# From batch 3 on, the softmax matrix is transposed in 32x32 blocks on VectorE and placed by a round trip through DRAM

## What was changed

- Batches 0 to 2 are transposed by TensorE as before, now 128 x 128 instead of 112 x 128 at a time. From batch 3 on, TensorE makes no transposes and VectorE no copy out of PSUM. Instead one VectorE instruction transposes the 128 x 384 probabilities in square blocks of 32 x 32 within SBUF, SyncE stores the result (192 KB) in a DRAM buffer, in order, and loads it again in 384-byte pieces to where `attend` reads it.
- The 112 queries of a batch are laid out as four groups of 28, each padded to 32. The weights of the score matmuls, the maxima, the exponentials and the normalising are then 128 rows high instead of 112. `attend` reads 112 columns still, as four runs of 28.
- The rows of the memory for `attend` are laid out on the host in the order that the round trip gives, from batch 3 on.
- VectorE transposes batch b+1 in iteration b. `attend` of batch b+1 is in iteration b+2. SyncE issues the store of the probabilities behind the memory loads of the iteration, the load of them behind the store of the iteration's output tile, and the load of the next rows of `x` after it.
- GpSimd zeroes the padding of the queries at the start.

```diff
+BY_PE = 3
...
+BLOCK = 32
+GROUPS = P // BLOCK
+ROWS = N // GROUPS
...
-        ident = sb("ident", [N, N])
+        ident = sb("ident", [P, P])
+        turned = sb("turned", [P, MT * P])
...
-        q_hi = sb("q_hi", [P, 2, KE, NG], F32R)
-        q_lo = sb("q_lo", [P, 2, KE, NG], F32R)
+        q_hi = sb("q_hi", [P, 2, KE, GROUP, GROUPS, BLOCK], F32R)
+        q_lo = sb("q_lo", [P, 2, KE, GROUP, GROUPS, BLOCK], F32R)
...
-        probsT = wq[:, :, :].rearrange("p k e -> p (k e)")[:, 0:2 * MT * N].rearrange("p (s n) -> p s n", s=2)
+        probsT = wq[:, :, :].rearrange("p k e -> p (k e)")[:, 0:2 * MT * P].rearrange("p (s n) -> p s n", s=2)
+        probsT_blocks = probsT.rearrange("p s (i t c) -> p s i t c", i=GROUPS, t=MT)
+        first_probsT = probsT.rearrange("p s (t i c) -> p s t i c", i=GROUPS, t=MT)
+        passed = nc.dram_tensor("passed", (2, GROUPS, P, MT * BLOCK), F32, kind="Internal").ap()
...
+        def q_rows(q, g, e):
+            return q[:, g % 2, e, :, :, 0:ROWS]
+
+        def by_rows(bank):
+            return bank[:, 0:NG].rearrange("p (j i c) -> p j i c", j=GROUP, i=GROUPS)
+
+        def turn(b):
+
+            return len(range(BY_PE + (b - BY_PE) % 2, b + 1, 2))
...
+            def put_probs(b):
+                sp.wait_ge(turned_ready, b - BY_PE + 1)
+                if b - BY_PE >= 2:
+                    sp.wait_ge(ld_probsT[b % 2], 16 * turn(b - 2))
+                sp.dma_start(passed[b % 2].rearrange("i q f -> (i q f)").rearrange("(p f) -> p f", p=P), turned[:, :])\
+                    .then_inc(put[b % 2], 16)
+
+            def load_probsT(b):
+                sp.wait_ge(put[b % 2], 16 * turn(b))
+                sp.wait_ge(aT_made, b - 1)
+                sp.dma_start(probsT[:, b % 2].rearrange("p (i f) -> p i f", i=GROUPS),
+                             passed[b % 2].rearrange("i q f -> q i f")).then_inc(ld_probsT[b % 2], 16)
...
+                if BY_PE <= b + 1 < B:
+                    put_probs(b + 1)
                 if gated_last is not None:
                     store(gated_last)
-                    if gated_last + XN < T:
-                        load_rows(gated_last + XN)
+                if BY_PE <= b + 1 < B:
+                    load_probsT(b + 1)
+                if gated_last is not None and gated_last + XN < T:
+                    load_rows(gated_last + XN)
...
-                rows = slice(j * N, (j + 1) * N)
+                if b == 0:
+                    pe.wait_ge(q_padded, 2)
                 pe.wait_ge(memT_hi_ready, b + 1)
                 if b:
                     pe.wait_ge(exp_made, b)
                 for e in range(KE):
                     cols = slice(e * M2, (e + 1) * M2)
                     pe.wait_ge(q_ready, KE * g + e + 1)
-                    pe.matmul(p_scores[0:N, 0:M2], q_hi[:, g % 2, e, rows], mem_t_hi[:, b % 2, cols],
+                    pe.matmul(p_scores[:, 0:M2], q_hi[:, g % 2, e, j], mem_t_hi[:, b % 2, cols],
                               start=(e == 0), stop=False)
-                    pe.matmul(p_scores[0:N, 0:M2], q_lo[:, g % 2, e, rows], mem_t_hi[:, b % 2, cols],
+                    pe.matmul(p_scores[:, 0:M2], q_lo[:, g % 2, e, j], mem_t_hi[:, b % 2, cols],
                               start=False, stop=False)
                 pe.wait_ge(memT_ready, b + 1)
                 for e in range(KE):
                     cols = slice(e * M2, (e + 1) * M2)
-                    mm = pe.matmul(p_scores[0:N, 0:M2], q_hi[:, g % 2, e, rows], mem_t_lo[:, b % 2, cols],
+                    mm = pe.matmul(p_scores[:, 0:M2], q_hi[:, g % 2, e, j], mem_t_lo[:, b % 2, cols],
                                    start=False, stop=(e == KE - 1))
                 mm.then_inc(scores_made, 1)
...
-                    mm = pe.transpose(p_probsT[:, t * N:(t + 1) * N], probs[0:N, b % 2, t * P:(t + 1) * P], ident[:, :])
+                    mm = pe.transpose(p_probsT[:, t * P:(t + 1) * P], probs[:, b % 2, t * P:(t + 1) * P], ident[:, :])
                 mm.then_inc(probsT_made, 1)
 
             def attend(b):
                 pe.wait_ge(ld_memN[b % GROUP], 16 * (b // GROUP + 1))
                 if b:
                     pe.wait_ge(aT_ready, b)
-                pe.wait_ge(probsT_ready, b + 1)
+                if b < BY_PE:
+                    pe.wait_ge(probsT_ready, b + 1)
+                else:
+                    pe.wait_ge(ld_probsT[b % 2], 16 * turn(b))
                 for e in range(KE):
                     for t in range(MT):
+                        p_t = (first_probsT[:, b % 2, t, :, 0:ROWS] if b < BY_PE
+                               else probsT_blocks[:, b % 2, :, t, 0:ROWS])
                         mm = pe.matmul(p_aT[:, e * N:(e + 1) * N],
                                        mem_n[:, b % GROUP, t * E + e * P:t * E + (e + 1) * P],
-                                       probsT[:, b % 2, t * N:(t + 1) * N], start=(t == 0), stop=(t == MT - 1))
+                                       p_t, start=(t == 0), stop=(t == MT - 1))
...
-                if b < B:
+                if b < BY_PE:
                     transpose_probs(b)
...
-                high(q_hi[:, g % 2, e], bank[:, 0:NG], q_hi_ready, SCORE_SCALE)
+                high(q_rows(q_hi, g, e), by_rows(bank), q_hi_ready, SCORE_SCALE)
 
             def exponentials(b):
                 act.wait_ge(max_made, b + 1)
-                if b >= 2:
+                if 2 <= b < BY_PE + 2:
                     act.wait_ge(probsT_made, b - 1)
-                nc.scalar.activation(probs[0:N, b % 2, 0:M], p_scores[0:N, 0:M], ACT.Exp,
-                                     bias=neg_max[0:N, b % GROUP:b % GROUP + 1],
-                                     accum_out=row_sum[0:N, b % GROUP:b % GROUP + 1]).then_inc(exp_made, 1)
+                elif b >= BY_PE + 2:
+                    act.wait_ge(turned_ready, b - BY_PE - 1)
+                nc.scalar.activation(probs[:, b % 2, 0:M], p_scores[:, 0:M], ACT.Exp,
+                                     bias=neg_max[:, b % GROUP:b % GROUP + 1],
+                                     accum_out=row_sum[:, b % GROUP:b % GROUP + 1]).then_inc(exp_made, 1)
...
+            def turn_probs(b):
+                dve.wait_ge(probs_ready, b + 1)
+                if b == BY_PE:
+                    dve.wait_ge(padded, 1)
+                    dve.wait_ge(q_padded, 2)
+                else:
+                    dve.wait_ge(put[(b - 1) % 2], 16 * turn(b - 1))
+                nc.vector.transpose(turned[:, :], probs[:, b % 2]).then_inc(turned_ready, 1)
 
             def read_probsT(b):
                 dve.wait_ge(probsT_made, b + 1)
                 if b >= 2:
                     dve.wait_ge(aT_made, b - 1)
-                nc.vector.tensor_copy(probsT[:, b % 2], p_probsT[:, 0:MT * N]).then_inc(probsT_ready, 1)
+                nc.vector.tensor_copy(probsT[:, b % 2], p_probsT[:, 0:MT * P]).then_inc(probsT_ready, 1)
...
                 if 1 < b < B - 2:
                     low_memory(b + 2)
+                if BY_PE <= b + 1 < B:
+                    turn_probs(b + 1)
                 if gated_last is not None:
                     output(gated_last)
...
+            spare = 2 * KE * GROUP * GROUPS * (BLOCK - ROWS)
+            nc.gpsimd.memset(turned[:, 0:spare], 0.0).then_inc(zeroed, 1)
+            pool.wait_ge(zeroed, 2)
+            for q in (q_hi, q_lo):
+                nc.gpsimd.tensor_copy(q[:, :, :, :, :, ROWS:].rearrange("p s e j i c -> p (s e j i) c"),
+                                      turned[:, 0:spare].rearrange("p (n c) -> p n c", c=BLOCK - ROWS)).then_inc(q_padded, 1)
...
-        "memN": lay(padded.reshape(B, MT, P, E).transpose(0, 2, 1, 3)).reshape(B, P, MT * E),
+        "memN": lay(np.concatenate([
+            padded[:BY_PE].reshape(BY_PE, MT, P, E).transpose(0, 2, 1, 3).reshape(BY_PE, P, MT * E),
+            padded[BY_PE:].reshape(B - BY_PE, GROUPS, MT, BLOCK, E).transpose(0, 3, 1, 2, 4).reshape(B - BY_PE, P, MT * E),
+        ])),
```

More of the change, by code:

```diff
@@ L138, in build @@
         probsT_made, probsT_ready = sem("probsT_made"), sem("probsT_ready")
+        q_padded, turned_ready = sem("q_padded"), sem("turned_ready")
+        put = [sem(f"put{s}") for s in (0, 1)]
+        ld_probsT = [sem(f"ld_probsT{s}") for s in (0, 1)]
         aT_made, aT_hi_ready, aT_ready = sem("aT_made"), sem("aT_hi_ready"), sem("aT_ready")
@@ L572, in low_q @@
                 dve.wait_ge(q_hi_ready, KE * g + e + 1)
-                nc.vector.scalar_tensor_tensor(out=q_lo[:, g % 2, e], in0=bank[:, 0:NG], scalar=SCORE_SCALE,
-                                               in1=f32(q_hi[:, g % 2, e]), op0=ALU.mult, op1=ALU.subtract)\
+                nc.vector.scalar_tensor_tensor(out=q_rows(q_lo, g, e), in0=by_rows(bank), scalar=SCORE_SCALE,
+                                               in1=f32(q_rows(q_hi, g, e)), op0=ALU.mult, op1=ALU.subtract)\
                     .then_inc(q_ready, 1)
@@ L578, in neg_row_max @@
                 dve.wait_ge(scores_made, b + 1)
```

(12 more changed lines are left out.)

## The program it belongs to

```python
memory_proj = einsum('bme,de->bmd', memory, W_mem)
scores = einsum('bnd,bmd->bnm', x, memory_proj) / sqrt(D)
attn = softmax(scores, axis=-1)
memory_context = einsum('bnm,bmd->bnd', attn, memory_proj)
gate = sigmoid(concat([x, memory_context]) @ W_gate.T + b_gate)
fused = x + gate * memory_context
out = fused * rsqrt(mean(fused ** 2) + EPS) * norm_w
```

## Where the time went without the edit

| what | value |
|---|---|
| time, median of 3 (lowest to highest) | 159.49 us (158.9 to 160.44) |
| the profiled execution: its own time, its span | 159.38 us, 157.3 us |
| TensorE matmul busy | 150.0 us, 95% |
| TensorE weight load busy | 131.2 us, 83% |
| VectorE, ScalarE, GpSimd busy | 98.1 us (62%), 66.4 us (42%), 44.8 us (28%) |
| mean granted TensorE clock | 0.991 |
| chain of work that ended last | TensorE 94%, VectorE 2%, ScalarE 1% |
| moved by DMA | 27.28 MB, mean 173 GB/s |
| DMA busy share, 0 to 35 us and 35 to 140 us | 0.93; 0.44, 0.44, 0.32 by 35 us stage |

### Profiler output for the unedited kernel

How to read it: one execution, slowest core, us unless ns; L and a number is a source line. 1 busy time by engine, 2 the same in 40 slices (tenths; PEclk the granted TensorE clock), 3 DMA queues, 4 the chain that set the end, 5 groups by cost and what they waited for, 6 DMA issues and landing times.

```text
span 157.3 us, 2314 instructions
## 1 busy us (share of the span) xinstructions
PE 150.0 (95%) x814; PEld 131.2 (83%) x814; DVE 98.1 (62%) x175; ACT 66.4 (42%) x143; POOL 44.8 (28%) x60
## 2 busy tenths in 40 slices
PE   7999999999999999999999999999999999999940
PEld 7888789889898888988989898989898989888830
DVE  0987999836766765773686717746565665444580
ACT  3787793425454254335514316404233342213341
POOL 1000008506636620560493105003131312222111
PEclk9999999999999999999999999999999999999996
DMA  4999999950337296433436453182453302210112
GB/s 147 390 413 405 418 395 394 417 211 6 100 114 219 75 317 243 165 100 109 139 113 199 174 165 95 72 279 88 134 192 105 133 0 73 69 67 18 48 67 69
DMA packets 11243, 27.28 MB, mean 173 GB/s; under 512 B 1248, under 2 KB 2528, under 8 KB 11232
## 3 DMA queue, kind: packets, MB, share of 16 engines
q1 hardware_dynamic: 10800, 26.55, 47.3%
q10 hardware_dynamic: 432, 0.59, 1.1%
HBM read 23.46 MB, written 3.67 MB: 173 GB/s over the span
## 4 chain that ended last, share of the span: by engine, by line
PE 94%; DVE 2%; ACT 1%; issue 1%; POOLq 0%; POOL 0%; DVEq 0%; ACTq 0%
PE p_aT L323 14%; PE p_logit L342 8%; PE p_logit L338 8%; PE p_logit L339 8%; PE p_logit L237 4%; PE p_logit L239 4%; PE p_logit L238 4%; PE p_ctx L238 4%; PE p_ctx L239 4%; PE p_ctx L237 4%; PE p_scores L297 4%; PE p_scores L304 3%; PE p_scores L299 3%; PE p_q L237 3%; PE p_q L238 3%; PE p_q L239 3%
## 5 line engine op out<-in xcount | busy, mean ns | idle before, releaser
L739 POOL TENSOR_TENSOR wg<-wg 128x512 f32<-128x512 f32 x12 | 15.3, 1274 | 46.7 <-DVE wg L607 46.7
L733 POOL TENSOR_TENSOR x_lo<-x_raw,x_hi 128x448 fp32r<-128x448 f32 x12 | 18.2, 1536 | 35.0 <-ACT x_hi L426 35.0
L471 ACT ACTIVATE wg<-wg 128x512 f32<-128x512 f32 x13 | 8.2, 632 | 38.9 <-DVE wg L602 38.9
L323 PE MATMUL p_aT<-wq,mem_n 128*128 128x112 f32 x192 | 24.0, 275 | 0.0
L338 PE MATMUL p_logit<-wg_hi,x_hi 128*128 128x512 f32 x56 | 23.3, 416 | 0.0
L323 PEld LDWEIGHTS p_aT<-wq,mem_n 128*128 128x128 f32 x192 | 22.8, 192 | 0.1
L339 PE MATMUL p_logit<-wg_hi,x_lo 128*128 128x512 f32 x56 | 22.0, 392 | 0.0
L553 DVE TENSOR_TENSOR mem_t_lo<-mem_t,mem_t_hi 128x752 fp32r<-128x752 f32 x16 | 15.1, 941 | 9.7 <-ACT mem_t_hi L426 9.6
L444 ACT ACTIVATE probs<-p_scores,neg_max 112x375 f32<-112x375 f32 x16 | 9.2, 574 | 23.7 <-DVE neg_max L579 23.7
L342 PE MATMUL p_logit<-wg_lo,x_hi 128*128 128x512 f32 x56 | 15.9, 394 | 0.1
L618 DVE SCALAR_TENSOR_TENSOR wg<-wg,rstd,bw 128x512 f32<-128x512 f32 x13 | 13.3, 1023 | 3.8 <-POOL rstd L746 3.8
(11 more groups left out here) (92 smaller groups left out, 291.0 us busy)
## 6 DMA issues: line engine op xcount, KB each, us to landing
mem_n<-memN SPq DMA_DIRECT2D x16, 384.0 KB, 4.2
mem_t<-memT SPq DMA_DIRECT2D x16, 376.0 KB, 4.7
wg<-xN SPq DMA_DIRECT2D x14, 256.0 KB, 2.7
out<-wg SPq DMA_DIRECT2D x13, 256.0 KB, 2.0
x_raw<-xT SPq DMA_DIRECT2D x3, 896.0 KB, 10.5
wg<-w_gateT SPq DMA_DIRECT2D x4, 512.0 KB, 6.8
wq<-w_mem SPq DMA_DIRECT2D x4, 128.0 KB, 3.7
wc<-w_memT SPq DMA_DIRECT2D x1, 512.0 KB, 10.2
```

The costliest lines, as they stand in the source:

```text
L323: mm = pe.matmul(p_aT[:, e * N:(e + 1) * N], mem_n[:, b % GROUP, t * E + e * P:t * E + (e + 1) * P], probsT[:, b % 2, t * N:(t + 1) * N], ...
L733: nc.gpsimd.tensor_tensor(x_lo[:, k, cols], x_raw[:, g % 2, k], f32(x_hi[:, k, cols]), ALU.subtract).then_inc(xs_lo_ok, 1)
L739: nc.gpsimd.tensor_tensor(x_nat[:, t % XN], x_nat[:, t % XN], gated[:, t % 2], ALU.add).then_inc(fused, 1)
```

## Expected

TensorE, gapless from 35 to 140 us and on 94% of the chain, was taken as the bound. The sum was 159.5 - 3.8 + 0.1 = 155.8 us; forecast 155.9 us, 8 times in 10 between 154.9 and 158.2.

## On the chip

Run time went down by 2.8%.

The changed kernel takes 155.25 us (median of 4, 154.99 to 155.61) against 159.9 us before (median of 4, one run more than in the table above; 158.9 to 160.44); the ratio is 0.9718, 95% interval 0.9693 to 0.9743, so 4.1 to 4.9 us less. The forecast was 155.9 us with a range of 154.9 to 158.2.

What follows compares the result with a forecast made beforehand.

Steps and rivals of the forecast that it cites:

- 13 x 0.29 = 3.8 us: Between scores and attention product: TensorE's three transposes, 0.29 us per iteration on the chain, go from thirteen batches, gaining 3.8 us.
- The 0.1 us charged for wider transposes in batches 0 to 2: TensorE, batches 0 to 2: transposing 128 rows instead of 112 costs about 0.04 us more each, 0.1 us in all.
- nothing for the wider weights of the score matmuls: Score matmuls on TensorE: they keep 376 moving columns, so their wider weights were counted as costing nothing.
- The new path must be in time: Last batch, scores to attention product: softmax, block transpose, store, load and queue take 10 to 11 us of 13 available.
- in small pieces: Round trip's load of the probabilities from DRAM: estimated at 3 to 4 us, after 2 us for the store.
- Batch 3, whose transfers were feared to meet the busy DMA of the start: Round trip of batch 3: other batches have more room, but its transfers meet the start's busy DMA; no size given.
- One transpose of about the same size: VectorE: a copy of 498 ns is exchanged for one 128x384 transpose of about the same size, off the path.
- The strongest way to the other side: Attention product, 1.34 us a batch: 28-column runs slow it by a third, losing 5.8 us, time 161.6 us; no separate chance.

## Review

### Why the prediction was right, and what its sum left out

**The main cause.** The kernel is faster because TensorE, which runs without a gap and sets the pace, no longer makes the transposes of 13 batches. With the transposes alone taken out of the kernel before, and nothing put in their place, it took 155.99 us where before took 159.65: 3.7 us, ratio 0.9787 (0.9754 to 0.9821). With equally many unused transposes put back into the changed kernel it took 159.04 us, 3.8 us more than the 155.25 us of the change. That is some 80% of the 4.65 us measured. The rest is the place of the SBUF tiles, below. All else that came with the change nets to nothing that these runs can tell: with its tiles back in their old place the changed kernel took 155.95 us, and the kernel before without its transposes 155.99.

**The term "13 x 0.29 = 3.8 us".** The prediction took the step of the three transposes in the chain, 0.29 us, times the 13 batches that lose them. It was the right term and nearly the right sum, in part by luck: two small errors cancel. A full iteration lost 0.32 us with its transposes, not 0.29 (8.24 us to 7.92 us with the transposes alone taken out). Part of the difference is in the attention product behind them, which takes 1.34 us in the chain after transposes and 1.32 us without. 13 x 0.32 would be 4.2 us. Two places gave some of that back. In the short iteration, the one without a tile's products between 94 and 100 us, the next scores now come so early that their last part waits for the low half of the memory from VectorE, 0.30 us:

```profile
97.56 0.30 PEld L346 LDWEIGHTS p_scores<-mem_t_lo,q_hi 128*128 128x128 f32 x2 [0.30 <-DVE mem_t_lo L602]
```

That iteration shrank only from 5.45 to 5.35 us. And at the end the chain of waits has left TensorE, whose share of it fell from 94% to 87%: it now runs through the gates and norms of tiles 11 and 12, on VectorE, ScalarE and GpSimd, up to the last bias (start us, us, engine, tile, line; the kernel after):

```profile
136.60 0.70 DVE wg L665
137.44 1.30 POOL wg L805
138.76 0.73 ACT wg L524 x2
139.84 0.56 POOL rstd L812
140.46 0.64 issue
141.10 0.69 DVE wg L660
141.81 0.64 ACT wg L520
142.48 0.70 DVE wg L665
143.27 0.71 DVE wg L672
144.00 0.73 ACT wg L524 x2
145.08 0.56 POOL rstd L812
145.70 0.63 issue
146.33 0.43 DVE wg L683
```

TensorE's last logit matmul ends at 146.10 us and the last bias starts at 146.33, where before it started 0.02 us behind it. The cost is 0.2 us so far. As long as the gates and norms stay as they are, this end would gain little from a still faster TensorE. Both places stand in the kernel before without its transposes as well (5.35 us; 0.19 us from the logit matmul's end to the bias), so they belong to the missing transposes and not to the new way round.

**The 0.7 us that the sum left out.** The prediction had no term for the matmuls that the diff leaves alone. They became faster all the same. The identity tile grew by 64 bytes a partition and moved the tiles behind it, among them the weights of 12 matmuls in each full iteration. The kernel before with nothing but this shift took 0.9952 of its time (0.993 to 0.9973), 0.8 us less by the ratio; the changed kernel with the shift undone took 155.95 us, 0.7 us more. The pitch of a full iteration, from one attention product to the next, moved by 0.05 us in both, from 8.24 to 8.19 and from 7.87 to 7.92. This is the term that the sum was short of: that the untouched matmuls keep their time was read from the code, where no address stands. The two causes make 3.7 + 0.7 = 4.4 us. That is what the 155.25 us of the changed kernel give against the 159.65 us that the kernel before took in 19 further runs; the 4.65 us rest on four runs of it with a median of 159.9, so the last 0.25 us are within the noise. The 0.1 us charged for wider transposes in batches 0 to 2 was right (0.33 instead of 0.29 us each), and so was nothing for the wider weights of the score matmuls (0.34 to 0.35 us for the last two of a batch, before and after). The changed layout with TensorE making all 16 transposes, 128 wide, took 159.61 us, as before. That fits: the wider transposes cost 16 x 0.04 = 0.6 us, and the place of the tiles gives as much back.

**"The new path must be in time".** The prediction let the softmax, the block transpose, the store and the load take 10 to 11 us of the 13 before the last attention product. They are in time. With VectorE writing its blocks straight where the attention product reads them and no transfers at all, the kernel took 155.38 us, no less than with them. For the last batch the scores were ready at 129.65 us and the load was issued at 135.73. With the 2.5 us that such a load takes by the median it lands near 138.2, 8.6 us after the scores and 3.6 us ahead of the attention product at 141.81. The estimate was too long in two terms: the block transpose began 2.1 us after the scores, not 3.4, and the load "in small pieces", estimated at 3 to 4 us, took 2.5. Batch 3, whose transfers were feared to meet the busy DMA of the start, had its load issued at 34.74 us, landing some 2.4 us later, and its attention product at 46.48. The memory loads landed later in the changed kernel (5.9 and 5.3 us for 4.2 and 4.7). Of the two, only those for the attention product are slower in every run with the round trip, 4.6 to 5.9 us against 4.0 to 4.3; TensorE waited for none of them.

**"One transpose of about the same size" on VectorE.** The block transpose of 128x384 took 571 ns for a copy of 498 (548 where the copy, too, is 128x384), off the path. The Trainium skill's page "VectorE: DVE Perf Modes", section "The three transpose paths", says that VectorE transposes 32x32 blocks only and stays in SBUF, and calls this useful for some layouts. The trace agrees that it stays in SBUF. This kernel makes its layout such a one: the blocks are placed by the transfers, and the order of memory rows that results is absorbed on the host.

**The strongest way to the other side** was an attention product slowed by a third, because it reads in runs of 28 columns; it would have cost 5.8 us. It did not happen: 1.32 us a batch against 1.34, and 1.33 where the runs of 28 stand behind TensorE's transposes as before.

### What to carry to other kernels

When one engine runs without a gap, an instruction moved off it is worth its step in the chain times its count, less what the next waits take back (here 0.4 of 4.2 us). The new way round may be long, as long as it ends before its consumer comes; check the issue queue and the slack of the last batch first. When a measured gain is larger than the sum, compare the groups that the diff does not touch before crediting the change: a resized tile shifts every address behind it. Test that with the shift alone, in both directions. And take a gain of a few tenths of a microsecond from the chain, not from four runs.

### What the runs showed of the hardware

Matmuls of 128x128 weights and 512 columns, unchanged in shape and data, took 393 to 398 ns by record, or 390 to 394 ns with the SBUF tiles behind the identity 64 bytes further: 12 of them in a row took 2.79 or 2.75 us. Others of the same shape, whose weights lie ahead of the resized tile, stayed at 391 to 394 ns (the group with the one right behind the attention product at 414 to 416). Over the kernel it is 0.4 to 0.5%. Which tile and which property of its place matters was not tried.

A transfer of 192 KB in pieces of 384 bytes from DRAM into SBUF landed in 2.5 us by the median (2.5 and 2.6 in two further runs), one of 192 KB in rows of 1536 bytes the other way in 2.4 us (1.9 and 2.6).

Three f32 transposes in a row cost the engine 0.29 us at 112 columns and 0.33 us at 128, and TensorE's granted clock read 1.00 in all stages up to 140 us with and without them. The Trainium skill's page "TensorE: Matmul & The Clock Gate", section "Part 4: PE-mode transpose", says that transposes do not count as activity for the clock gate in the same way; in this stream of matmuls no run shows a loss of clock from them.
